# Pacing GpSimd's indirect scatters in a decoder layer with a mixture of experts

**Trace summary.** How to read it: one execution, slowest core, us unless ns; L and a number is a source line. 1 busy time by engine, 2 the same in 40 slices (tenths; PEclk the granted TensorE clock), 3 DMA queues, 4 the chain that set the end, 5 groups by cost and what they waited for, 6 DMA issues and landing times.

```text
span 659.0 us, 12945 instructions
## 1 busy us (share of the span) xinstructions
PE 591.4 (90%) x3852; PEld 364.0 (55%) x3852; DVE 478.6 (73%) x1310; ACT 363.2 (55%) x745; POOL 325.1 (49%) x397
## 2 busy tenths in 40 slices
PE   5968899999999999989887999989767999998884
PEld 2533534444443434314443777768556899997851
DVE  0359788887878788601984788886575978988786
ACT  1412266767666565874454754545344667776653
POOL 8423313142523244254396563666664777775540
PEclk9989999999999999989998999989898999999999
DMA  5659695260735520000960000212225887677766
GB/s 179 161 162 170 146 285 78 44 100 20 99 56 62 90 38 12 19 20 4 310 248 1 1 0 1 70 70 79 78 79 164 250 279 235 209 221 250 269 224 224
DMA packets 52113, 82.51 MB, mean 125 GB/s; under 512 B 11936, under 2 KB 29600, under 8 KB 51744
## 3 DMA queue, kind: packets, MB, share of 16 engines
q1 hardware_dynamic: 45184, 62.26, 37.9%
q0 software_dynamic: 6864, 19.44, 8.0%
HBM read 53.38 MB, written 32.48 MB: 130 GB/s over the span
## 4 chain that ended last, share of the span: by engine, by line
PE 55%; DVE 19%; DMA 8%; POOL 7%; issue 5%; ACT 3%; SPq 3%; DVEq 0%; ACTq 0%; POOLq 0%
PE ps L1533 10%; PE ps L1509 9%; PE ps L1492 7%; DVE neg_max L957 6%; PE ps L1803 6%; POOL expert_slots L755 4%; DMA v_group<-expert_slots 3%; PE ps L1826 3%; PE ps L1699 3%; PE ps L1718 2%; PE ps L1497 2%; PE ps L1782 2%; POOL stacks L647 2%; PE ps L1641 1%; DMA expert_parts<-expert_outputs 1%
## 5 line engine op out<-in xcount | busy, mean ns | idle before, releaser
L957 DVE TENSOR_REDUCE neg_max<-ps 128x1 f32<-128x512 f32 (+3 forms) x304 | 181.6, 654 | 41.8 <-PE ps L1497 25.4
L792 ACT ACTIVATE temps<-ps 128x1024 f32<-128x1024 f32 (+1 forms) x192 | 147.5, 812 | 80.3 <-PE ps L1509 80.3
L680 POOL TENSOR_SCALAR_AFFINE_SELECT temps<-temps 128x256 f32<-128x256 f32 x128 | 52.3, 412 | 150.3 <-ACT temps L792 149.4
L1492 PE MATMUL ps<-stacks 96*128 96x512 bf16 (+3 forms) x384 | 105.3, 331 | 11.4 <-DMA stacks<-qk_parts 5.0
L1509 PE MATMUL ps<-stacks 99*128 99x512 bf16 (+3 forms) x384 | 93.9, 330 | 3.6 <-DMA stacks<-m_rows 2.0
L762 POOL DMA_INDIRECT expert_outputs<-x_T,w_o_xqkv x79 | 77.3, 978 | 33.5 <-issue 17.7
L1533 PE MATMUL ps<-temps,v_group 128*32 128x512 f32 (+3 forms) x768 | 82.7, 502 | 1.8 <-POOL temps L680 1.4
L755 POOL DMA_INDIRECT expert_slots<-x_tok,w_o_xqkv x64 | 63.5, 992 | 25.9 <-issue 17.5
L1803 PE MATMUL ps<-w_split,block_x 128*128 x474 | 70.2, 284 | 0.8 <-DVE block_x L1379 0.8
L1509 PEld LDWEIGHTS ps<-stacks 99*128 99x128 bf16 x384 | 27.1, 98 | 76.6 <-ACT temps L792 50.0
L1492 PEld LDWEIGHTS ps<-stacks 96*128 96x128 bf16 x384 | 37.2, 98 | 48.7 <-DVE neg_max L957 20.5
(11 more groups left out here) (221 smaller groups left out, 1109.7 us busy)
## 6 DMA issues: line engine op xcount, KB each, us to landing
stacks<-qk_parts SPq DMA_DIRECT2D x96, 128.0 KB, 5.7
v_group<-expert_slots SPq DMA_DIRECT2D x79, 138.5 KB
qk_parts<-temps SPq DMA_DIRECT2D x8, 768.0 KB, 4.4
w_raw<-in_w SPq DMA_DIRECT2D x4, 1024.0 KB, 10.2
early_parts<-expert_outputs SPq DMA_DIRECT2D x4, 1024.0 KB, 7.4
expert_slots<-in_pad SPq DMA_DIRECT2D x16, 138.5 KB
expert_slots<-in_pad SPq DMA_DIRECT2D x1, 2077.5 KB
x_T<-in_xT SPq DMA_DIRECT2D x4, 512.0 KB, 6.8
```

Source lines behind the costliest of these rows:

```text
L680: nc.gpsimd.affine_select(diag, diag, [[0, 2], [1, P]], ALU.is_ge, zero, base=0, channel_multiplier=-1).then_inc(b_cut, 1)
L792: nc.scalar.activation(pt[:, n % 4, :, 0:w], ps[:, 2 + 2 * (n % 2):4 + 2 * (n % 2), 0:w], ACT.Exp, scale=SCALE).then_inc(b_exp, 1)
L957: nc.vector.tensor_reduce(nmx[:, c, h0:h0 + nh, i], ps[:, A_BANKS[n % 3], 0:w * nh].rearrange("p (h k) -> p h k", h=nh), axis=AX.X, op=ALU ...
L1492: last = nc.tensor.matmul(ps[:, A_BANKS[n % 3], w * s:w * s + w], qs[0:KR, ua, h0 + s, P * i:P * i + P], ks[0:KR, ua, h0 + s, CH * c:CH * ...
```

**Old kernel.**

| what | value |
|---|---|
| time, median of 3 runs | 659.42 us (658.68 to 662.68) |
| the profiled execution's own time | 660.79 us |
| its span | 659.0 us |
| TensorE busy | 591.4 us, 90% |
| VectorE busy | 478.6 us, 73% |
| ScalarE busy | 363.2 us, 55% |
| GpSimd busy | 325.1 us, 49% |
| GpSimd, L755, scatter into expert slots, x64 | 63.5 us, mean 992 ns |
| GpSimd, L762, scatter of block outputs, x79 | 77.3 us, mean 978 ns |
| share of the chain that ended last | PE 55%, DVE 19%, DMA 8%, POOL 7% |
| of it GpSimd at L755 | 4% |
| queue of GpSimd's transfers | 6864 packets, 19.44 MB |

**Task.**

```python
x = _layernorm(x + self_attention(x))
x = _layernorm(x + cross_attention(x, ctx, mask))
scores = _sigmoid(xt @ gate_w.T)                      # T x 16
_, idx = lax.top_k(scores + gate_b, TOPK)             # TOPK = 4
w = jnp.take_along_axis(scores, idx, axis=-1)
w = w / jnp.sum(w, axis=-1, keepdims=True) * ROUTE_SCALE
comb = jnp.zeros((T, 16)).at[jnp.arange(T)[:, None], idx].add(w)
for e in range(16):                                   # a scan
    y = y + comb[:, e, None] * (_silu_and_mul(xt @ w13[e].T) @ w2[e].T)
y = y + _silu_and_mul(xt @ w13_s.T) @ w2_s.T
x = _layernorm(x + y)
```

**Change tried.**

`PIECES` goes from 3 to 2. In routing groups 2 and 3, GpSimd waits after every third scatter until all of the group's scatters so far have landed (at 3, 6, 9, 12 and 15 of 16). In the block stage, the scatter of block b waits until that of block b-2 has landed.

```diff
-PIECES = 3
+PIECES = 2
...
                         pool.wait_ge(r_index, q + 1)
                         pool.wait_ge(r_comb, q + 1)
                         pool.wait_ge(ln_done, NT + FIRST[q + 1])
+                    done = TOPK * (t - FIRST[q]) + k
+                    if q >= 2 and done and done % 3 == 0:
+                        pool.wait_ge(scattered[q], 16 * done)
                     pool.indirect_dma_start(
                         slots, bass.IndirectOffsetOnAxis(ridx[:, t, k:k + 1].bitcast(U32), 0),
                         xe[:, t, :], None).then_inc(scattered[q], 16)
...
             for b in range(NBK):
                 u, kept = kept_by(b)
                 pool.wait_ge(yb_kept[u], kept)
+                if b >= 2:
+                    pool.wait_ge(landed[(b - 2) % YB], 16 * ((b - 2) // YB + 1))
                 pool.indirect_dma_start(sums_of, bass.IndirectOffsetOnAxis(idxs[:, b:b + 1].bitcast(U32), 0),
                                         yb[:, b % YB, :], None).then_inc(landed[b % YB], 16)
```

**Effect.** Run time went up by 8.9%.

The changed kernel takes 720.49 us (median of 10 runs, 717.58 to 728.83) against 662.23 us for the kernel before (10 runs beside them): a ratio of 1.0891, 95% interval 1.085 to 1.0931. It is 58.3 us slower. The ratios here are of fast runs alone, without the longest of the ten, 728.83 us, in which the chip was in its slower state.

The account below looks back on a forecast made before the run. GpSimd, waiting for landings, was taken to bound the block stage: outputs start near 541 us, 156 us of scatters lead to 697, a 24 us tail gives 721, less 5 for two scatters per step: 716 us, range 694 to 738.

Parts of the forecast that it names:

- The block stage bound by GpSimd at 1.98 us per block, 156 us for 79: In the 79 expert blocks, a scatter pair costs 0.96 + 2.9 + about 0.1 = 3.95 us, against TensorE's 1.40 per block.
- Output scatters start near 541, by 25 us of waits less 8 hidden: Five landing waits in each of routing groups 2 and 3 add 25 us, some 8 in idle time; outputs start 541, not 524.66.
- The first 16 blocks hidden by the ring of 16 buffers: At the block stage's start, 16 output buffers hide GpSimd's slower pace for 16 blocks; then ScalarE, VectorE and TensorE wait.
- The tail of 24 us: After the last output scatter starts, near 697 us, the rest of the layer takes 24 us, giving 721.
- 5 us won by two scatters per step: In the attention steps, two scatters instead of three take a third off GpSimd's 26 us on the chain; 5 us counted.
- The other side: In the block stage, landings fall to about 1.8 us, a pair fits in 2.8, giving 654 us; faster by over 1%: 4%.

**Why the prediction was right.**

The forecast was 716 us, 694 to 738; 720.5 was measured. The main cause is the one named: with two output scatters in flight GpSimd's pace is set by the landing time. With this wait alone added to the kernel before, the layer took 708.7 us against 660.3, 48.4 of the 58.3 us, and with one in flight instead of two it took 824.9. The ten waits in the last two routing groups cost 17.3 us (671.2 with them and without the wait at the outputs, 654.0 without either), and two scatters per step win 6.3. The mechanism was right; that the sum came within 5 us is in part luck, as two of its terms show.

- **The block stage bound by GpSimd at 1.98 us per block, 156 us for 79.** Measured 2.02, and 157.7 us between first and last. The product held, its terms did not. The step was that a pair of scatters costs 0.96 us for the instruction, 2.9 for the landing and about 0.1 for the wake. The landing counts from the start of a scatter, so the 0.96 us of the instruction were counted twice; from landing to the next start it takes 0.75 us, not 0.1; and the mean landing in the stage is 3.3 us (the 45 that the trace ties; 2.4 undisturbed, up to 6.9 beside loads). The 2.9 was the median of only two landings, 2.41 and 3.36 us: the trace of the kernel before ties no more to the 30 scatters of that stretch. So 0.96 us too much stood against 0.65 and 0.4 too little. Undisturbed a pair takes 3.15 us; the mean over the stage is 2 x 2.02 = 4.04, next to the 3.95 of the sum. The errors cancelled.
- **Output scatters start near 541, by 25 us of waits less 8 hidden.** They started at 541.00 in the one execution profiled, and at 536.17 in that of the kernel without the wait at the outputs, where GpSimd does the same up to there; so the place is confirmed to some 5 us, and the exact hit is luck. The ten waits for landing idled GpSimd for 26.4 us, of which some 3 us would have passed between the scatters anyway. Another part fell into the 6.1 us of idle time that GpSimd had before the last group's first scatter, of which the change left 0.3; the forecast had put that at 8. In the whole layer, as the difference of two kernels with and without them, the waits cost 17.3 us. They can act through the first block's load, which waits for group 2, and through the later start of the outputs; how the cost divides was not isolated.
- **The first 16 blocks hidden by the ring of 16 buffers.** This did not come about. In the changed kernel ScalarE waits for landings from 541 on, because GpSimd comes to the outputs with the ring already full. It changes nothing in the sum, which followed GpSimd's clock.
- **The tail of 24 us.** It took 22.1 us; the first two of the six final loads were issued at 672.02, before the last output scatter at 698.74.
- **5 us won by two scatters per step.** Alone it made the kernel 6.3 us faster, 654.0 us.
- **The other side: landing falls to about 1.8 us with fewer in flight and TensorE keeps its pace.** It does not fall: with a single scatter in flight the least and the median landing are 2.4 us, so with two in flight a pair takes 3.15 us against the 2.8 that two blocks of TensorE need.

An independent price agrees. The Trainium skill, page "DMA: Bandwidth & Descriptors", section "Anatomy of one DMA — SWDGE (gpsimd) path", puts a transfer of GpSimd's at about 2.0 us plus its bytes over 436 GB/s, and most of the 2.0 us down to the receipt of the last write. For 128 rows of 1 KB that is an estimate of 2.3 us. The traces agree with it where nothing else is moved, at 2.4 us, and go beyond it beside the loads of SyncE, where 3.7 in the median and up to 6.9 were measured.

The stretching has a measured side and an argued one. Measured: 2.4 us in the median at a DMA share of 0.23 and 3.7 at 0.69; the landings of 5.3 to 6.9 us on the changed kernel's chain begin 0.5 to 4.1 us after SyncE issued a load of summed parts; and with one scatter in flight there are 5.8 and 6.9 us behind such loads too, so other scatters in flight are not needed for it. That it is the loads of SyncE which stretch them is read from that coincidence; block loads follow each of them, and no run took either away. The same page, section "Latency and other measured facts", gives HBM 0.2 us of access in the mean and 2 us at high load. By these figures an estimate of a landing at high load is 1.8 us on top of 2.4, 4.2 us; the longest landings here are beyond that, and no run tells whether the rest is queueing in the engines.

**What to carry to other kernels.**

A limit on transfers in flight is a rate limit: the consumer gets (number in flight) / (landing + wake-up). Compare it with the pace of the stage before setting it, at the landing time under load, and look how many landings a median rests on. A ring of buffers does not help once it is full, as it was here from the first output scatter on. Two in flight give 1.57 us per block even with undisturbed landings, where TensorE needs 1.40; that would be some 13 us over the 78 steps, and the landings beside loads made it 48.

A compound change can hide a good part: two scatters per step instead of three is worth 6.3 us alone (654.0 against 660.3), most likely since short powers of the layer norm queue behind scatters on the same engine. Spread long issues thinly on an in-order engine that others wait for; don't make it wait for landings.

**What the hardware showed that was not expected.**

- From the landing of an output scatter to the start of the one that waits for it, 0.75 us pass (621.50 to 622.25), but only about 0.27 us in the routing groups, as these rows of the changed kernel's chain show. Both are waits for a landing on the same engine; why they differ is open.

```profile
484.42 2.59 DMA expert_slots<-x_tok,w_o_xqkv
487.01 0.27 issue
487.28 0.95 POOL expert_slots L758
```

- A landing takes from 2.4 to 6.9 us even with a single output scatter in flight. Two and three in flight have nearly the same median (3.0 and 2.9 us), so no run shows that the scatters lengthen each other's landings.
- TensorE's granted clock was 0.76 of full speed in the mean, between its levels of 1.2 and 2.4 GHz, in the stretch of 609 to 632 us in which it was busy 8.54 of 23 us, and 1.00, the level of 2.4 GHz, in the kernel before from 550 to 588 us, where it was busy throughout. As GpSimd set the pace, that cost nothing that can be seen here.
